# Halving the tensors between a concatenated convolution and an attention, moving a mixer into the spectral loop, and reordering a top-2 gate

### What is the reference?

```python
x = x + deformable_conv(group_norm(x))
y = conv_block(x, cv1); y = y + bottleneck0(y); y = y + bottleneck1(y)
xc = bn(concat([conv1x1(y, cv3), conv1x1(x, cv2p)]))      # concatenated convolution
x = conv_block(where(xc >= 0, xc, 0.1 * xc), cv4)          # hard swish
t = tokens(x)
# second attention: linear, causal, with elu(q) + 1 and elu(k) + 1
t = t + linear_attention(ln(t))
# spectral stage: causal convolution of each channel with 16 filters, then small mixing matrices
t = t + stu(ln(t))
# third attention: softmax(q k / sqrt(32)) v within an image (256 tokens)
t = t + softmax_attention(ln(t))
# gating: softmax over 8 experts, the two best, their probabilities divided by their sum
h = ln(t)
p = softmax(h @ router_w + router_b); top_p, top_i = top_k(p, 2)
top_p = top_p / sum(top_p)
t = t + sum_k(top_p[k] * (h @ expert_w[top_i[k]] + expert_b[top_i[k]]))
```

### What does the change do?

From the concatenated convolution to q, k of the second attention, every step works on one batch half of 256 columns at a time, in banks of its own. `keep_clock` counts are changed. The mixer of the earlier tokens, their norm and their transposes are issued inside the second pass of spectral blocks; the third attention's q and k are made by batch halves, the second half and v after the first scores. The first turn of the third attention's sums comes before the last values. The gate drops the softmax division, finds the first expert from the logits, and takes `top_p` as exp over (1 + second exp). Half of the fourth expert sum goes from VectorE to TensorE.

```diff
+            image_half = [slice(b2 * T, (b2 + 1) * T) for b2 in range(B2)]
+            def normed_half(i, b2, bank):
+                dve.wait_ge(conv_ps, 6 + B2 * (i - 5) + b2)
+                step(V.tensor_scalar(lin[:, image_half[b2]], PS[:, bank, 0:T], ...
+            for b2, cols in enumerate(image_half):
+                normed_half(5, b2, CAT_BANK[b2])
+                V.scalar_tensor_tensor(cat[:, cols], lin[:, cols], 0.1, ...).then_inc(conv_ready, 1)
+            dve.wait_ge(conv_ready, 7)
+            for b2, cols in enumerate(image_half):
+                normed_half(6, b2, CV4_BANK[b2])
+                step(V.tensor_scalar(relu3[:, cols], lin[:, cols], 3.0, 0.0, ALU.add, ALU.max))
+                V.scalar_tensor_tensor(hid[:, cols], relu3[:, cols], 6.0, ...).then_inc(conv_ready, 1)
...
+            for b2 in range(B2):
+                dve.wait_ge(std2_ready, b2 + 1)
+                V.reciprocal(tok_r[:, groups], tok_v[:, groups]).then_inc(rstd2_ready, 1)
+            for b2, cols in enumerate(image_half):
+                dve.wait_ge(centred2, b2 + 1)
+                dve.wait_ge(rstd2_ps, b2 + 1)
+                V.tensor_tensor(ln2_b[:, cols], ln2_b[:, cols], PS[:, RSTD2_BANK[b2], 0:T], ...
+            for b2, cols in enumerate(image_half):
+                dve.wait_ge(exp2_ready, 2 * b2 + 1)
...
# VectorE, spectral tail
+            read_blocks(range(NBLOCK // 2))
+            mixed_norm(0)      # add the mixer, then mean, centre, square, sum, reciprocal, scale: 256 columns
+            read_blocks(range(NBLOCK // 2, NBLOCK))
+            mixed_norm(1)
+            keys(0)
...
+                if b == 1:
+                    keys(1)
+                if b == 2:
+                    values()
...
# VectorE, gate
-            dve.wait_ge(gate_exp, 1)
-            step(V.tensor_reduce(best[:], gate[:], AX.X, ALU.add))
-            step(V.reciprocal(best[:], best[:]))
-            step(V.tensor_tensor(gate[:], gate[:], over_experts(best[:]), ALU.mult))
-            first_best(gate, top1, hot1)       # five instructions
-            step(V.scalar_tensor_tensor(gate2[:], hot1[:], -2.0, gate[:], ALU.mult, ALU.add))
-            first_best(gate2, top2, hot2)
+            step(V.scalar_tensor_tensor(hot1[:], gate2[:], 0.0, rank, ALU.is_equal, ALU.mult))
+            step(V.tensor_reduce(best[:], hot1[:], AX.X, ALU.max))
+            step(V.tensor_tensor(hot1[:], hot1[:], over_experts(best[:]), ALU.is_equal))
+            dve.wait_ge(gate_exp, 1)
+            step(V.scalar_tensor_tensor(gate2[:], hot1[:], -2.0, gate[:], ALU.mult, ALU.add))
+            step(V.tensor_reduce(top2[:], gate2[:], AX.X, ALU.max))
+            V.tensor_scalar(top1[:], top2[:], 1.0, None, ALU.add)
+            step(V.tensor_tensor(hot2[:], gate2[:], over_experts(top2[:]), ALU.is_equal))
+            V.reciprocal(top1[:], top1[:])
+            step(V.tensor_tensor(hot2[:], hot2[:], rank, ALU.mult))
+            step(V.tensor_reduce(best[:], hot2[:], AX.X, ALU.max))
+            step(V.tensor_tensor(hot2[:], hot2[:], over_experts(best[:]), ALU.is_equal))
             step(V.tensor_tensor(hot1[:], hot1[:], hot2[:], ALU.add))
-            step(V.tensor_tensor(top1[:], top1[:], top2[:], ALU.add))
-            step(V.reciprocal(best[:], top1[:]))
             step(V.tensor_tensor(gate[:], gate[:], hot1[:], ALU.mult))
-            step(V.tensor_tensor(gate[:], gate[:], over_experts(best[:]), ALU.mult))
+            step(V.tensor_tensor(gate[:], gate[:], over_experts(top1[:]), ALU.mult))
...
# ScalarE
+            for b2, cols in enumerate(image_half):
+                act.wait_ge(q2_ps, b2 + 1)
+                A.activation(q_exp[:, cols], PS[:, Q2_BANK[b2], 0:T], ACT.Exp, bias=m_("bq2")).then_inc(exp2_ready, 1)
...
             act.wait_ge(tT_ps, 1)
             A.activation(tT[:], PS[:, 5, :], ACT.Copy, scale=1.0 / 6.0).then_inc(tT_ready, 1)
...
+            for b2 in range(B2):
+                act.wait_ge(q3_ps, b2 + 1)
+                A.activation(q3[:, b2 * T:(b2 + 1) * T], PS[:, Q3_BANK[b2], 0:T], ACT.Identity, ...
...
# TensorE
+            centre2(0)
+            keep_clock(1)
+            var2(0)
+            centre2(1)
+            keep_clock(1)
+            rstd2(0)
+            var2(1)
+            keep_clock(2)
+            rstd2(1)
...
-            keep_clock(10, 4)
+            keep_clock(2, 1)
             pe.wait_ge(k2_ready, 1)
             pe.wait_ge(q2_ready, 1)
...
-            keep_clock(3, 0)
+            keep_clock(3, 6)
             turn2(1)
-            keep_clock(11, 0)
+            keep_clock(20, 6)
             pe.wait_ge(shift_zero, 2)
...
+                        if u is u_hi and x == NBLOCK // 2:
+                            mixers(0)
+                        if u is u_lo and x == NBLOCK // 2:
+                            half_to_channels(0)
+            mixers(1)
+            keep_clock(13)
+            half_to_channels(1)
+            keep_clock(2)
+            pe.wait_ge(nA_ready, TH)
+            queries_keys(0)
+            keep_clock(1)
...
             scores3(range(4))
-            pe.wait_ge(val3_ready, 1)
-            keep_clock(7, 0)
+            queries_keys(1)
+            for n in range(NB):
+                last = M.matmul(PS[:, V3_BANK, n * P:(n + 1) * P], nA[:, n * P:(n + 1) * P], m_("v3"), ...
...
+            turn_sums(0)
             values3(6)
-            turn_sums(0)
...
             def expert_sum(n):
-                o = PS[:, EXPERT_BANK[n], 0:P]
+                w = P if n < NB - 1 else 2 * C
+                o = PS[:, EXPERT_BANK[n], 0:w]
...
-            for n in range(NB - 1):
+            for n in range(NB):
                 expert_sum(n)
```

More of the change, by code:

```diff
@@ L869, in _ @@
[L869 to L872, removed]
+            half = NB * BQ // B2
+            for b2 in range(B2):
+                groups = slice(b2 * half, (b2 + 1) * half)
+                dve.wait_ge(std2_ready, b2 + 1)
+                V.reciprocal(tok_r[:, groups], tok_v[:, groups]).then_inc(rstd2_ready, 1)
@@ L940, in _ @@
             V.tensor_tensor(expert_lo[:], m_("expert"), expert_hi[:].bitcast(F32), ALU.subtract).then_inc(expert_split, 1)
[L941 to L957, removed]
+            def read_blocks(xs):
+                for x in xs:
+                    dve.wait_ge(spec_ps, x + 1)
+                    for q in (2, 3):
+                        V.tensor_copy(*quadrant(x, q)).then_inc(spec_read_v, 1)
@@ new lines, in mixed_norm, with tokens, packed, groups @@
+            def mixed_norm(h):
+                def tokens(v):
+                    return v.rearrange("t (b h q c) -> t b h q c", b=B2, h=TH, c=C)[:, :, h]
+                def packed(v):
+                    return v[:, h * T:(h + 1) * T].rearrange("t (b q c) -> t b q c", b=B2, c=C)
+                def groups(v):
+                    return v[:, h * half:(h + 1) * half].rearrange("t (b q) -> t b q", b=B2)
+                def spread(v):
+                    return groups(v).unsqueeze(3).broadcast_to([P, B2, BQ, C])
+                dve.wait_ge(mixer_ps, h + 1)
+                step(V.tensor_tensor(tokens(tT[:]), tokens(tT[:]),
+                                     PS[:, MIXER_BANK[h], 0:T].rearrange("t (b q c) -> t b q c", b=B2, c=C), ALU.add))
+                step(V.tensor_reduce(groups(tok_s[:]), tokens(tT[:]), AX.X, ALU.add))
+                step(V.scalar_tensor_tensor(packed(tok_c[:]), spread(tok_s[:]), -1.0 / C, tokens(tT[:]), ALU.mult, ALU.add))
+                step(V.tensor_tensor(packed(tok_q[:]), packed(tok_c[:]), packed(tok_c[:]), ALU.mult))
+                V.tensor_reduce(groups(tok_v[:]), packed(tok_q[:]), AX.X, ALU.add).then_inc(tok_var, 1)
+                dve.wait_ge(tok_std, B2 + h + 1)
+                step(V.reciprocal(groups(tok_r[:]), groups(tok_v[:])))
+                V.tensor_tensor(tokens(tok_n[:]), packed(tok_c[:]), spread(tok_r[:]), ALU.mult).then_inc(tok_normed, 1)
@@ L1018, in _, with weighted_by_gate @@
+            def weighted_by_gate(n, q0, q1):
                 dve.wait_ge(expert_ps, n + 1)
[L1019 to L1023, removed]
@@ L1024, in _ @@
-            n = NB - 1
[L1025 to L1028, removed]
+                bank = EXPERT_BANK[n] + q0 // 2
+                out_, k = weighted[:, n, q0 * E * C:q1 * E * C], (q1 - q0) // 2
@@ new lines, in weighted_by_gate @@
+                V.tensor_tensor(out_.rearrange("t (r c) -> t r c", c=C),
+                                PS[:, bank:bank + k, :].rearrange("t k (r c) -> t (k r) c", c=C),
+                                gate[:, n * BQ + q0:n * BQ + q1, :].rearrange("t q e -> t (q e)").unsqueeze(2)
+                                .broadcast_to([P, (q1 - q0) * E, C]), ALU.mult).then_inc(expert_read, 1)
+            for n in range(NB - 1):
+                weighted_by_gate(n, 0, BQ)
+            n = NB - 1
+            weighted_by_gate(n, 0, 2)
@@ L1030, in _ @@
+            weighted_by_gate(n, 2, BQ)
+            dve.wait_ge(expert_read, NB + 1)
```

(146 more changed lines are left out.)

126 lines of the change are left out of this document (44 added, 82 removed).

### Where does the old version spend its time?

One profiled execution on the slowest core, in us unless ns is written; L12 is line 12 of the kernel. 1 busy time (PEld: TensorE's weight loads), 2 busy tenths in 40 slices (PEclk: granted clock), 3 DMA queues, 4 the chain that ended last, 5 costly groups with the idle time before them and its releaser, 6 DMA issues.

```text
span 297.5 us, 5623 instructions
## 1 busy us (share of the span) xinstructions
PE 270.3 (91%) x2095; PEld 171.1 (58%) x2095; DVE 211.7 (71%) x390; ACT 166.3 (56%) x330; POOL 118.4 (40%) x115
## 2 busy tenths in 40 slices
PE   8996789898989898999999997999899998998896
PEld 8584434333433243333334565777799997757776
DVE  3959979999988998999985335187392035566695
ACT  8462889888978897888862120563221031682401
POOL 5000559799977897898771000050600000000000
PEclk9999979999999999999999999999799999999999
DMA  6723334604044004400004639900000000000001
GB/s 207 184 39 40 57 59 126 176 3 79 2 82 82 0 2 76 85 0 1 2 2 125 209 132 151 116 2 0 2 2 0 2 0 2 1 2 1 0 2 35
DMA packets 42333, 15.56 MB, mean 52 GB/s; under 512 B 39289, under 2 KB 40578, under 8 KB 42050
## 3 DMA queue, kind: packets, MB, share of 16 engines
q1 hardware_dynamic: 42306, 15.20, 24.1%
HBM read 8.24 MB, written 2.49 MB: 36 GB/s over the span
## 4 chain that ended last, share of the span: by engine, by line
PE 46%; DVE 27%; POOL 11%; ACT 9%; issue 6%; DMA 1%; SPq 0%; DVEq 0%; ACTq 0%
PE PS L1561 9%; PE PS L1338 9%; POOL prod L546 6%; DVE prod L771 4%; PE PS L1354 4%; PE PS L1402 3%; ACT hat_x L1080 3%; DVE mhat L762 2%; ACT upper L1068 2%; PE PS L1244 2%; PE PS L1537 2%; PE PS L1691 2%; PE PS L1416 2%; PE PS L1573 1%; DVE dw_part L657 1%
## 5 line engine op out<-in xcount | busy, mean ns | idle before, releaser
L771 DVE TENSOR_TENSOR prod<-PS,hat_x 128x1024 f32<-128x1024 f32 x72 | 87.3, 1213 | 2.9 <-PE PS L1338 2.6
L546 POOL TENSOR_TENSOR prod<-prod 128x512 f32<-128x512 f32 x62 | 78.8, 1281 | 18.1 <-DVE prod L771 17.9
L1338 PE MATMUL PS<-mhat,img 64*128 64x512 f32 (+1 forms) x320 | 80.6, 586 | 4.0 <-DVE prod L771 3.6
L1074 ACT ACTIVATE abs_x<-PS 128x512 f32<-128x512 f32 x72 | 43.1, 599 | 17.3 <-PE PS L1325 14.7
L1338 PEld LDWEIGHTS PS<-mhat,img 64*128 64x128 f32 x320 | 27.6, 188 | 21.6 <-issue 15.2
L1244 PE MATMUL PS<-idle 128*128 128x128 f32 x286 | 38.3, 285 | 1.0 <-POOL idle L524 1.0
L1080 ACT ACTIVATE hat_x<-abs_x 128x1024 f32<-128x1024 f32 x36 | 38.3, 1063 | 0.0
L1244 PEld LDWEIGHTS PS<-idle 128*128 128x128 f32 x286 | 35.5, 198 | 4.0 <-issue 3.0
L762 DVE SCALAR_TENSOR_TENSOR mhat<-PS,upper 128x256 f32<-128x256 f32 x72 | 30.2, 419 | 7.1 <-ACT upper L1068 6.3
L1324 PEld LDWEIGHTS PS<-rows,above 48*128 48x128 bf16 x72 | 6.7, 93 | 39.5 <-issue 39.4
L1354 PE MATMUL PS<-prod,deform 128*32 128x256 f32 x328 | 25.5, 389 | 3.2 <-POOL prod L546 2.3
(11 more groups left out here) (298 smaller groups left out, 438.0 us busy)
## 6 DMA issues: line engine op xcount, KB each, us to landing
taps<-taps_dram SPq DMA_DIRECT2D x16, 120.0 KB, 4.0
cblock<-cblock_dram SPq DMA_DIRECT2D x1, 1585.5 KB, 6.7
mix<-mix_dram SPq DMA_DIRECT2D x1, 1462.0 KB, 7.1
taps_dram<-taps_half SPq DMA_DIRECT2D x4, 256.0 KB, 3.6
taps_dram<-taps_half SPq DMA_DIRECT2D x4, 224.0 KB, 2.4
deform<-deform_dram SPq DMA_DIRECT2D x1, 788.5 KB, 6.6
matrices<-m_plus_dram SPq DMA_DIRECT2D x4, 128.0 KB, 3.8
matrices<-m_minus_dram SPq DMA_DIRECT2D x4, 128.0 KB, 3.8
```

The costliest lines, as they stand in the source:

```text
L546: nc.gpsimd.tensor_tensor(prod[:, q % NPROD, k, :, 0], prod[:, q % NPROD, k, :, 0], prod[:, q % NPROD, k, :, 1], ALU.add).then_inc(both_re ...
L771: V.tensor_tensor(prod[:, q % NPROD, k].rearrange("p h s t -> p h (s t)"), PS[:, S1 + 2 * k:S1 + 2 * k + 2, :], hat_x[:, q % NBUF], ALU.mu ...
L1074: A.activation(abs_x[:, h], PS[:, X_REP, :], ACT.Abs).then_inc(abs_x_ready, 1)
L1338: last = M.matmul(PS[:, S1 + 2 * k + h, c0:c1], img[half, b, k, :], mhat[half, q % NBUF, c0:c1], start=True, stop=True)
```

### How long did it take before?

| what | value |
|---|---|
| time, median of 3 | 298.15 us |
| profiled execution, its time | 299.3 us |
| profiled execution, its span | 297.5 us |
| TensorE (PE) busy | 270.3 us, 91% of the span |
| VectorE (DVE) busy | 211.7 us, 71% |
| ScalarE (ACT) busy | 166.3 us, 56% |
| 180 to 192.5 us (concatenated convolution, norm) | PE 11.32, DVE 4.43, ACT 3.34 us busy |
| 215.9 to 242.35 us (spectral blocks) | PE 26.42, DVE 11.00, ACT 5.29 us busy |
| 242.35 to 250.9 us (mixer, norm) | PE 7.20, DVE 5.20, ACT 1.05 us busy |
| 281 to 287.2 us (gate) | PE 6.20, DVE 5.33, ACT 0.18 us busy |

### Faster or slower?

The kernel now needs 0.72% less time.

The changed kernel takes 296.65 us (median of 9, 295.6 to 300.9) against 299.15 us for the kernel before in the same comparison (median of 9). The ratio is 0.9928, with a 95% interval of 0.9899 to 0.9956: faster by 0.7%, or 2.15 us of 299.15 (the two medians differ by 2.50), where 6.3 us were forecast. Every ratio here is taken over the executions within 1.5% of the fastest of the same kernel, so this one rests on eight of the nine and leaves out the one at 300.9 us. The profiled execution took 296.84 us, of which the span is 295.1 us; the kernel before's span was 297.5 us, so the two traces differ by 2.4 us and can be laid side by side.

A forecast was written before the change was run, and what follows sets the result against it. It took latency along the chain of waits as the bound, no engine being full. Terms of -4.5, -0.7, -1.5, -0.7 and +1.1 summed to -6.3 us, giving 291.8 us, range 289.0 to 294.8.

The forecast's parts named there:

- The third attention: Turning the probabilities for its sums earlier, before the last values, was to give -0.7 us.
- thinned fillers: Slower case: fewer fillers let the clock fall to 1.2 GHz before the spectral blocks, costing about 9 us, 301 us; chance 0.03.
- Halving the convolution and the second attention's head: Third 1x1 convolution to second attention's q: 256-column halves cut 12.0 us to 8.3, masking about 5 us earlier; -4.5 us.
- The DMA of the spectral filters' coefficients: Taps arriving about 193 us, then 3.5 us of ScalarE conversion, were to hold back the second attention's sums.
- The shifts: Ahead of the spectral blocks, twenty fillers instead of eleven were to keep TensorE at full clock; -0.7 us.
- The overreach of the twenty fillers: Fillers ahead of the shifts were to run perhaps 0.3 us too far, against about 1 us gained at full clock.
- The spectral tail: Half the mixer leaves the end and norm steps halve; scores 3 us earlier, exponentials held by the table load; -1.5 us.
- The gate and the expert sums: Kernel's end: shorter gate counts at most 0.9 us, eighteen more instructions in the fourth sum cost 2.0; +1.1 us.

### Why the prediction missed

The forecast was 291.8 us, 6.3 us less than the 298.15 us of the kernel before, with a range of 289.0 to 294.8. Measured were 296.65 us, outside of it, and a gain of 2.15 us. The direction was right; a change of less than 1% had been given a chance of 0.05. The main cause of the small gain is TensorE's clock in the third attention: the change takes away seven filler products (products that nobody reads, there to keep TensorE busy) ahead of its first turn (the transposes of the probabilities), TensorE stands still for 1.67 us, and then runs 7 us at 1.2 instead of 2.4 GHz. With those fillers put back alone the kernel took 293.94 us, inside the range, at a ratio of 0.981 to the kernel before instead of 0.993, and the attention from first exponential to last values fell from 15.56 to 12.41 us. "TensorE: Matmul & The Clock Gate" in the Trainium skill says in Part 1 that the array is at half rate by default and activity releases it, and that the number of slow products at a kernel's start differs from run to run. The runs here show such a difference in the middle of a kernel: a pause of 1.58 us ahead of the shifts was followed by a fall in two traced executions and by none in a third.

**The third attention was forecast at 0.7 us less, and took 1.65 us more.** This is the step that failed. Turning the sums earlier did pay: VectorE weights them 0.04 us after the last values begin, not 1.53, so 1.5 us less. But the whole stretch was priced as in the kernel before, where it ran at full clock, and the clock was put at nothing; the fall cost 3.1 us. In the eight traces, the four without fillers at that place have the fall and the four with them have none. The forecast did name thinned fillers as the way to a slower kernel, at 301 us and 3 in 100, but looked for the fall ahead of the spectral blocks. It never went from one removed filler to the pause at that place, which can be read off the diff: the exponentials don't come earlier with the scores, so the wait for them is empty.

**Halving the convolution and the second attention's head was forecast at 4.5 us less.** It gave 4.35 up to the norm that the shifts wait for, so the size was right. Its parts were less so. The chain from the third 1x1 convolution to the second attention's q was reckoned at 8.3 us and took 9.0 to the first half's q, and masking started 4.4 us earlier, not 5. The fillers had held the scores, as said (the forecast's twenty are instructions, ten products, of which two products remain). The DMA of the spectral filters' coefficients was to hold back the attention's sums; ScalarE did wait 1.03 us for it, but was done within 0.2 us of the values, so that limit cost next to nothing.

**The shifts were forecast at 0.7 us less, and took 1.3 us less** (6.50 to 5.20 us), at full clock instead of 0.73. The overreach of the twenty fillers was right: 0.4 us from the norm to the first shift, where the forecast had perhaps 0.3. With eleven fillers put back the shifts fell to 0.73 again and took 6.50 us.

**The spectral tail was forecast at 1.5 us less, and gave 0.2.** The scores came 2.0 us nearer, not 3. The forecast let half of the mixer leave the end, but TensorE is busy throughout the spectral blocks, so the half that moved in, with its transposes, lengthened them from 26.42 to 28.42 us; behind the blocks the stretch to the scores fell by 4.0 us (13.01 to 9.03). That the exponentials would not follow was right: they came 1.78 us later after the scores, since ScalarE's table load stood behind the second half's q. With that q made ahead of the scores, and three of the fillers ahead of the first turn, the exponential came 3.82 instead of 5.40 us behind the first q product.

**The gate and the expert sums were forecast at 1.1 us more, and took 0.54 more.** The mechanism was right: TensorE issues expert products until its first sum, so only part of the shorter gate counts, and the fourth sum's eighteen instructions took 1.97 us even at 64 columns. From the first expert product to the first sum 0.69 us were gained; TensorE's pause there, which the forecast put at 0.9 us, was 0.73 in the kernel before and is gone. From the first sum to the end of ScalarE's last copy 1.63 us were added. The term was too large since the last two stores no longer go out together, as the code has it: 2.4 us from the end of ScalarE's last copy to the end of the span became 2.0. With that sum back on VectorE and the attention's fillers in place, the stretch from the first sum to the end was 1.4 us shorter.

**What no term held:** the traced execution after the change lost 1.26 us to a fall of the clock around 30 us, in work that the change doesn't touch. Of eight profiled executions with the same instructions there, five show it, three don't. The third 1x1 convolution starts at 180.5 to 181.9 us in the five and at 179.3 to 179.4 in the three. The five are all of changed kernels; a sixth changed one had none. Whether that is chance was not settled.

What stays open is why the mean clock is low enough (0.983 or less) for the third attention's fall in all nine executions of the changed kernel, but in at most four of ten when the same fillers are taken out of the kernel before, whose time then stayed the same (ratio 1.0005, 0.9974 to 1.0036). There TensorE paused for 1.91 us, longer than in the changed kernel. So the price of these fillers is shown for the changed kernel only.

### What carries over to other kernels?

Price every filler that a change removes by the pause that it leaves in the new schedule, not in the old one: seven fillers, 1.6 us of TensorE's time, were worth 3 us in the changed kernel, and nothing that the time shows in the kernel before. Work moved into a stretch in which its engine is already full stays on the path. When a step is halved, look at what each in-order engine has between the halves; here a table load behind the second half undid the earlier start of the first. Before work is moved to another engine because that one looks spare, find which of them ends last: here the reduction on VectorE was already hidden.

### What did the runs show of the hardware?

- Pauses of TensorE between 1.0 and 1.9 us were followed by a fall to 1.2 GHz in some executions and not in others, with the same instructions around them: 1.58 us ahead of the shifts (0.73 of the clock in the kernel before and with eleven fillers in the changed one, 1.00 in the kernel before without its seven fillers further on), 1.02 to 1.03 us ahead of the second mixer (1.00 in the changed kernel and with the seven fillers alone, 0.72 in the four other traces of changed kernels). Of the pause ahead of the third attention's first turn, 1.67 or 1.91 us, all four traces show a fall, but not all executions have a mean clock low enough for one.
- A filler is not free once the clock has fallen: 26 filler instructions took 4.78 us at the low clock and 3.15 at the full one. At full clock they ended 0.38 us before the transposes behind them could start; at the low one the transposes had to wait for them.
- Expert-sum products of 64 columns took the same 0.112 us for an instruction as those of 128 columns (1.80 and 1.79 us for sixteen).
